# Causal mask added by TensorE, row maxima by tensor_reduce, value products in two visits

### What does this kernel compute?

```python
scores = (jnp.einsum('bhnd,bhmd->bhnm', q_r, k_r)
          + jnp.einsum('bhnd,bhmd->bhnm', q_i, k_i)) / jnp.sqrt(jnp.float32(hd))
causal = jnp.tril(jnp.ones((N, N), dtype=bool))
scores = jnp.where(causal[None, None], scores, -jnp.inf)
probs = _softmax(scores, axis=-1)
out_r = jnp.einsum('bhnm,bhmd->bhnd', probs, v_r)
out_i = jnp.einsum('bhnm,bhmd->bhnd', probs, v_i)
```

### What was edited?

The mask becomes a 128 by 128 bf16 tile. The first pass of a slot is left as an open accumulation; one more matmul, the bf16 identity times the mask, adds the mask to the diagonal blocks of the bank and closes it. In the third slot of a head the two blocks change places, so that their diagonals lie side by side and one matmul of 256 columns masks both. VectorE's fused add and maximum with an accumulator becomes a plain `tensor_reduce` maximum over the bank. The four key blocks of a group's value products, one in each of slots 7 to 10, become block 0 in slot 8 and blocks 1, 2 and 3 in slot 10.

```diff
-PV_SLOT = 7
+PV_SLOTS = (8, 10)
+PV_CHUNKS = ((0,), (1, 2, 3))
...
-P1_BLOCKS = (((3, 0),), ((2, 0),), ((0, 0), (1, P)))
+P1_BLOCKS = (((3, 0),), ((2, 0),), ((1, 0), (0, 2 * P)))
+DIAGONALS = ((3 * P, 1), (2 * P, 1), (P, 2))
...
-        causal = sb("causal", [P, N])
+        causal = sb("causal", [P, P], BF16)
...
-                for qb, at in P1_BLOCKS[j]:
+                for i, (qb, at) in enumerate(P1_BLOCKS[j]):
                     end = at + (qb + 1) * P
-                    if slot == SLOTS - 1 and qb and works(t + group_at(g, 2)[0]):
-                        last.then_inc(stack_used, 1)
                     last = nc.tensor.matmul(ps[:, at:end], lhsT=q_stack[0:STACK, g, h, qb * P:(qb + 1) * P],
-                                            rhs=k_stack[0:STACK, g, h, 0:(qb + 1) * P], start=True, stop=True)
-                last.then_inc(sq_ready, 1)
+                                            rhs=k_stack[0:STACK, g, h, 0:(qb + 1) * P], start=i == 0, stop=False,
+                                            skip_group_check=True)
+                if slot == SLOTS - 1 and works(t + group_at(g, 2)[0]):
+                    last.then_inc(stack_used, 1)
+                at, n = DIAGONALS[j]
+                nc.tensor.matmul(ps[:, at:at + n * P], lhsT=ident_b[:, :],
+                                 rhs=causal[:, :].unsqueeze(1).to_broadcast([P, n, P]), start=False, stop=True,
+                                 skip_group_check=True).then_inc(sq_ready, 1)
...
-                        if PV_SLOT <= slot < PV_SLOT + TT:
-                            pv_block(t, tv, g, slot - PV_SLOT)
+                        if slot in PV_SLOTS:
+                            for kb in PV_CHUNKS[PV_SLOTS.index(slot)]:
+                                pv_block(t, tv, g, kb)
...
                 for qb, at in P1_BLOCKS[j]:
-                    row = ps[:, at:at + (qb + 1) * P]
-                    last = nc.vector.tensor_tensor_reduce(
-                        out=row, in0=row, in1=causal[:, N - (qb + 1) * P:N], scale=1.0, scalar=LOWEST,
-                        op0=ALU.add, op1=ALU.max, accum_out=max_row[:, g % 2, h, qb:qb + 1])
+                    last = nc.vector.tensor_reduce(max_row[:, g % 2, h, qb:qb + 1],
+                                                   ps[:, at:at + (qb + 1) * P], AX.X, ALU.max)
                 last.then_inc(max_done, 1)
```

More of the change, by code:

```diff
@@ L28 @@
 ACT = mybir.ActivationFunctionType
+AX = mybir.AxisListType
 P = 128
@@ L45 @@
 MASKED = -1.0e30
-LOWEST = -3.0e38
 SCALE = float((HD // 2) ** -0.5)
@@ L901, in _ @@
             own(nc.gpsimd.memset(causal[:, :], 0.0))
-            nc.gpsimd.affine_select(out=causal[:, N - P:N], in_=causal[:, N - P:N], compare_op=ALU.is_ge, fill=MASKED,
+            nc.gpsimd.affine_select(out=causal[:, :], in_=causal[:, :], compare_op=ALU.is_ge, fill=MASKED,
                                     base=0, pattern=[[-1, P]], channel_multiplier=1)
```

### Where does the old version spend its time?

How to read it: one execution, slowest core, us unless ns; L and a number is a source line. 1 busy time by engine, 2 the same in 40 slices (tenths; PEclk the granted TensorE clock), 3 DMA queues, 4 the chain that set the end, 5 groups by cost and what they waited for, 6 DMA issues and landing times. The chain is left out here.

```text
span 461.9 us, 9637 instructions
## 1 busy us (share of the span) xinstructions
PE 395.9 (86%) x2844; PEld 200.2 (43%) x2844; DVE 343.3 (74%) x1360; ACT 292.0 (63%) x606; POOL 206.9 (45%) x395
## 2 busy tenths in 40 slices
PE   2656786999899998999899989998999899989735
PEld 2332422344444554455445544545454445443323
DVE  5667585688898879887988888888888698851122
ACT  1240382677587768776787768785878486757311
POOL 6341243255455545455544644564555335425310
PEclk9985597999999999999999999999999999998985
DMA  3135345235532373327422662256325632100000
GB/s 120 40 103 182 131 139 202 99 104 179 197 116 99 123 243 139 102 94 240 180 92 92 205 221 99 92 180 227 103 82 170 220 106 80 56 3 25 23 1 23
DMA packets 48727, 56.95 MB, mean 123 GB/s; under 512 B 5688, under 2 KB 42552, under 8 KB 48696
## 3 DMA queue, kind: packets, MB, share of 16 engines
q1 hardware_dynamic: 48696, 56.58, 36.4%
HBM read 28.91 MB, written 25.69 MB: 118 GB/s over the span
## 5 line engine op out<-in xcount | busy, mean ns | idle before, releaser
L775 DVE CUSTOM_DVE_ANT_0 sq<-sq,causal 128x512 f32<-128x512 f32 (+3 forms) x512 | 241.2, 512 | 57.4 <-PE sq L444 55.2
L580 ACT ACTIVATE probs<-st 128x384 f32<-128x384 f32 (+1 forms) x384 | 197.3, 530 | 97.7 <-PE st L421 94.5
L421 PE MATMUL st<-q_stack,k_stack 99*128 99x512 bf16 (+3 forms) x512 | 136.8, 309 | 24.4 <-DMA q_stack<-shift_T 13.9
L444 PE MATMUL sq<-k_stack,q_stack 96*128 96x512 bf16 (+3 forms) x512 | 136.6, 311 | 9.7 <-DMA k_stack<-parts 3.7
L421 PEld LDWEIGHTS st<-q_stack,k_stack 99*128 99x128 bf16 x512 | 42.6, 98 | 127.4 <-ACT probs L580 81.1
L459 PE MATMUL po<-probs,v_ones 128*32 128x512 f32 (+3 forms) x1024 | 96.9, 453 | 0.9 <-POOL probs L939 0.9
L939 POOL TENSOR_SCALAR_AFFINE_SELECT probs<-probs 128x512 f32<-128x512 f32 x128 | 77.8, 635 | 44.3 <-PEq L546 44.3
L775 DVE DVE_READ_ACCUMULATOR2_ANT max_row<- 128x1 f32 x512 | 73.3, 143 | 0.0
L444 PEld LDWEIGHTS sq<-k_stack,q_stack 96*128 96x128 bf16 x512 | 45.6, 100 | 35.4 <-DVE max_row L775 14.5
L954 POOL TENSOR_TENSOR parts<-rest,parts 128x512 bf16<-128x512 f32 x32 | 37.0, 1157 | 39.7 <-ACT parts L675 39.7
L918 POOL TENSOR_SCALAR shift<-max_row 128x16 bf16<-128x16 f32 x32 | 8.3, 259 | 67.8 <-PEq L552 67.3
(11 more groups left out here) (90 smaller groups left out, 411.8 us busy)
## 6 DMA issues: line engine op xcount, KB each, us to landing
stacks_dram<-parts SPq DMA_DIRECT2D x30, 384.0 KB, 3.2
q_stack<-stacks_dram SPq DMA_DIRECT2D x30, 384.0 KB
k_stack<-stacks_dram SPq DMA_DIRECT2D x30, 384.0 KB
stacks_dram<-parts SPq DMA_DIRECT2D x30, 256.0 KB, 3.5
stacks_dram<-parts SPq DMA_DIRECT2D x30, 128.0 KB, 3.6
x_in<-in_x_dram SPq DMA_DIRECT2D x8, 256.0 KB, 2.8
x_res<-in_x_dram SPq DMA_DIRECT2D x8, 256.0 KB, 2.7
out_dram<-y SPq DMA_DIRECT2D x8, 256.0 KB, 2.7
```

Source lines behind the costliest of these rows:

```text
L421: last = nc.tensor.matmul(ps[:, at:at + N - kb * P], lhsT=k_stack[0:SHIFTED, pg, h, kb * P:(kb + 1) * P], rhs=q_stack[0:SHIFTED, pg, h, kb ...
L444: last = nc.tensor.matmul(ps[:, at:end], lhsT=q_stack[0:STACK, g, h, qb * P:(qb + 1) * P], rhs=k_stack[0:STACK, g, h, 0:(qb + 1) * P], sta ...
L580: nc.scalar.activation(probs[:, pg % 2, h, lo:hi], st_bank[slot % ST][:, 0:hi - lo], ACT.Exp, scale=SCALE).then_inc(exp_done, 1)
L775: last = nc.vector.tensor_tensor_reduce(out=row, in0=row, in1=causal[:, N - (qb + 1) * P:N], scale=1.0, scalar=LOWEST, op0=ALU.add, op1=AL ...
```

### How fast was the old version?

| | us |
|---|---|
| median of 3 runs (lowest, highest) | 465.42 (465.22, 466.32) |
| span of the profiled execution | 461.9 |
| TensorE matmuls busy | 395.9 (86%) |
| VectorE busy | 343.3 (74%) |
| ScalarE busy | 292.0 (63%) |
| GpSimd busy | 206.9 (45%) |
| masked maxima, 512 operations of VectorE (line 775) | 241.2 |
| their 512 accumulator reads (line 775) | 73.3 |
| value products, 1024 matmuls (line 459) | 96.9 |
| first-pass scores, 512 matmuls (line 444) | 136.6 |

### What was predicted before the run?

The prediction took TensorE to set the pace in the steady stretch. It summed 465.4 + 7 (TensorE's net 14 us, about half hidden) - 4 (VectorE) to about 468.5 us, predicting 468 us, 457 to 477 us in 8 of 10 cases.

### Did it help?

The changed kernel takes 477.36 us (median of 5 runs, 477.15 to 483.88) against 465.42 us.

What follows compares the result with a forecast made beforehand.

Steps and rivals of the forecast that it cites:

- The mask's 512 columns a head cost 29 us of TensorE's stream: TensorE, score matmuls: 512 more columns in three matmuls per head cost 0.23 us, 29 us over 128 heads.
- About half of TensorE's net gain hides in its waits for the exponentials: TensorE, score-only slots: of 14 us net added, waits for exponentials hide about half, leaving +7 us.
- Two visits fewer to the value products in each group give back 15 us: TensorE, value products: about 0.24 us a visit, two of four visits removed in 32 groups, 15 us.
- VectorE's shorter work returns only 3 to 5 us: VectorE loses 512 accumulator reads and the mask operand; mostly waiting for TensorE, it returns 3 to 5 us, mostly first groups.
- +29 - 15, halved, less 4: Whole kernel: mask columns 29 us, less 15 us for visits, net 14 halved to +7, less 4 for VectorE.

### Why was the prediction wrong?

The measured 477.36 us lies just above the range of 457 to 477 us. The forecast of 468 us had the right side, but 2.6 of the 11.9 us lost.

The main cause is the mask matmuls on TensorE. With the plain maxima and the two visits in place, leaving the mask out brings 477.36 down to 460.38 us, 17.0 us; with four visits to the value products in each group the mask costs 18.6 us (483.08 against 464.53; the shortest runs of these two are 17.3 us apart). A sequence is worked in four groups, here numbered 0 to 3. In groups 1 and 2, nearly half of the time, TensorE had no idle time before the change, 10.91 of 10.91 us and 11.74 of 11.74 us, and the added columns lengthen these two groups about one for one: by 1.73 us with two visits and 2.08 us with four, for 1.84 us of added stream.

Point by point:

- *The mask's 512 columns a head cost 29 us of TensorE's stream.* Right: the trace after shows 0.06 us for a mask matmul of 128 columns and 0.11 us for one of 256.
- *About half of TensorE's net gain hides in its waits for the exponentials.* This step failed. The forecast took the 14 us that the mask adds and the merged visits do not give back, and halved it, on the ground of a mean over the whole steady stretch, where weight loads waited 48 us of 240. These 14 us measured 12.8, 477.36 us for the whole change against 464.53 us with the plain maxima alone, so almost nothing of them was hidden. Most of those waits lay under running matmuls: in groups 1 and 2 of one sequence weight loads waited 4.4 us for the exponentials, and the matmuls show no idle time there. Per group the busy times say that groups 1 and 2 had no slack and groups 3 and 0 all of it, 1.9 us of 25: group 0 waits for the small load that brings the row maxima to the second pass, issued in group 3, and its reader starts about 7.8 us after that issue (7.90 us before, 7.83 after), whatever TensorE has to do in between. Of the mask's 29 us alone about 40% was hidden, nearly all of it in groups 3 and 0.
- *Two visits fewer to the value products in each group give back 15 us.* Mis-sized: merging the visits, and nothing else, took the kernel from 465.81 to 463.31 us, 2.5 us, and beside the mask it was worth 5.7 us by the medians, 2.6 us by the shortest runs. The fixed cost per visit was read rightly from the timeline. But the visits between scores had been what let ScalarE catch up. A group has 12 slots, each with one portion of scores; with visits in slots 8 and 10 alone, three slots of scores in a row made TensorE wait 0.5 us for the exponentials ahead of the first visit. With visits in slots 7 and 10 the kernel took 462.25 us, no better: in group 1 three slots of scores in a row then stand between the visits, with a wait of 0.4 us ahead of the second, and group 3 became shorter, but the wait for the load of the maxima grew to 1.92 us.
- *VectorE's shorter work returns only 3 to 5 us.* Right in kind, and smaller: the plain maxima (tensor_reduce) without a mask measured 464.53 against 465.81 us, not distinguishable from no change, and 2.9 us less on top of two visits (463.31 to 460.38). VectorE's wait for TensorE rose by 22 us in the 240 us stretch instead.

Step by step through the measured kernels: 465.8, less 1.3 for tensor_reduce, plus 18.6 for the mask, less 5.7 for two visits, is 477.4 us (each term is the difference of two medians, so the sum closes of itself). The prediction's sum had +29 - 15, halved, less 4. That its 14 us before the halving came near the measured 12.8 is luck: the mask hid some 11 us of its stream, and the visits failed to give back some 9 of their 15.

What stays open: why the small load takes near 8 us in that group; what the merged visits' freed time waits for in groups 0 and 3, beside that load; and how much of the mask's price is weight loads that no longer hide. Narrowing the mask matmuls to half their columns brought only 3.5 of 17 us back (473.82 us), so the price is not the columns alone.

### What carries over to other kernels?

Ask for busy time per repeated group before spreading an engine's added work over a mean: here the engine had zero slack in half of the groups and waited for a transfer in the other half, and the same columns cost full price in the one and about a fifth or less in the other (at most 0.4 of 1.84 us). A fixed cost saved by merging two visits is only worth what the freed slots can use; a visit between slots of scores may be the time in which another engine catches up. Moving work from an engine that waits (VectorE, 27 of 240 us) to one that is full (TensorE, 230 of 240 us) is paid by the full one.

### What did the runs show of the hardware?

TensorE's clock fell in the middle of the steady stretch after a wait. In the profiled execution of the change the small load of the row maxima came late twice, once because it was issued 1.6 us later in its group, once because its reader started 9.1 us after the issue and not near 7.8; TensorE waited 2.2 us and 1.9 us. The first of these, by TensorE's timeline and by the busy times of the stretch behind it (the granted clock is the number after the five busy times):

```profile
179.96 0.39 PE L423 MATMUL st<-q_stack,k_stack 99*128 99x512 bf16 x1 [2.24 <-DMA q_stack<-shift_T]
```

```profile
180.50:184.00 3.50, 3.50 (x20) 3.08 (x19) 1.23 (x3) 1.40 (x3) 2.49 (x8) 0.52 0.40 149
184.00:188.00 4.00, 4.00 (x31) 2.65 (x30) 4.00 (x11) 3.59 (x9) 2.20 (x4) 0.99 0.35 140
```

The granted clock was 0.52 for 3.5 us, that is the 1.2 GHz level, and then 0.99 again. The group around it lasted 15.16 us (177.86 to 193.02), where the same group of the next sequence lasted 12.00 us with a wait of 0.65 us and the clock at 1.00: 3.2 us for 1.6 us of longer waiting. The length of the wait alone does not say whether the clock falls. In the kernel before with nothing changed but the value products, in two visits in slots 7 and 10, it was 1.00 in the stretch behind a wait of 2.18 us and 0.57 in the one behind a wait of 2.19 us:

```profile
267.27 0.39 PE L422 MATMUL st<-q_stack,k_stack 99*128 99x512 bf16 x1 [2.18 <-DMA q_stack<-shift_T]
...
314.87 0.61 PE L422 MATMUL st<-q_stack,k_stack 99*128 99x512 bf16 x1 [2.19 <-DMA q_stack<-shift_T]
```

```profile
267.20:271.00 3.80, 3.34 (x25) 2.63 (x26) 2.89 (x13) 2.41 (x6) 2.96 (x8) 1.00 0.41 147
314.80:318.50 3.70, 3.63 (x18) 2.91 (x19) 1.56 (x6) 0.83 (x2) 2.80 (x8) 0.57 0.41 151
```

VectorE's plain maximum over 512 columns took 680 ns against 702 ns for the fused add and maximum over the same bank (means by shape; over the four shapes it is 22 to 53 ns shorter), so beyond the accumulator read of 143 ns, which ran partly beside the next operation, little was saved.
